# Segment products of one graph layer: sums moved from the vector engine into the matmul engine's accumulator, in five batches

## The edit

VectorE only multiplies. Each product (8 tiles, 256 numbers in each partition) goes to one of eight `term` buffers, and TensorE adds it with a float32 matmul through the identity to the columns of a PSUM tensor of all eight banks, at an offset that it reads into a register. Each batch opens the banks with a matmul of zeros and closes them with another. VectorE and ScalarE copy four banks each to `o` in SBUF, and the sum over edges of equal target follows as before. There are five batches of 8 tiles in place of two of 20, so 320 products in place of 128; the loop over paths is unrolled, the registers are loaded for two paths at a time (four values) on VectorE and for four paths on TensorE, and the coded word with its decoding is gone. The edge rows have two buffers, and the normalisation of batch b + 2 stands behind the products of batch b.

```diff
--- before.py
+++ after.py
@@ -1663,9 +1663,9 @@
                 node_groups(pe, turn, body)
 
 
-BT = ET // 2
-TERMS = 4
-BG = BT // GT
+BT = 8
+BATCHES = ET // BT
+TERMS = 8
 
 
 def path_products(nc, t, rows, edge_attr, paths, coeffs):
@@ -1680,26 +1680,34 @@
         def sem(what):
             return nc.alloc_semaphore(f"path_{what}")
 
-        h, attr, o = sb("h", [P, ET, D]), sb("attr", [P, BT, D]), sb("o", [P, BT, D])
-        term = sb("term", [P, TERMS, BT, EXT])
+        h, attr, o = sb("h", [P, ET, D]), sb("attr", [P, 2, BT, D]), sb("o", [P, SEG, BT, EXT])
+        term = sb("term", [P, TERMS, BT * EXT])
         same = sb("same", [P, 2, GT, P])
-        coef, ids, code = sb("coef", [P, PATHS]), sb("ids", [1, PATHS, 3], I32), sb("code", [1, PATHS // 2], I32)
-        code_f = sb("code_f", [1, 2, PATHS])
-        psum = [ctx.enter_context(nc.psum_tensor(f"path_ps{i}", [P, D], F32)) for i in range(8)]
+        coef, ids = sb("coef", [P, PATHS]), sb("ids", [1, PATHS, 3], I32)
+        pair_at, sum_at = sb("pair_at", [1, PATHS, 2], I32), sb("sum_at", [1, PATHS], I32)
+        nothing_row = sb("nothing_row", [1, D], BF16)
+        total = ctx.enter_context(nc.psum_tensor("path_total", [P, SEG * BT * EXT], F32))
         norm = make_norm(nc, ctx, "pathn")
-        cut = make_cut_sum(nc, ctx, 0, t.ends[0], "path_cut", psum[0])
-        consts, coded_step = sem("consts"), sem("coded_step")
-        ALL = 2 * BG
-        gathered, attr_got, scattered = [sem(f"gathered{b}") for b in range(ALL)], sem("attr_got"), sem("scattered")
-        relued, cleared, multiplied, accumulated = sem("relued"), sem("cleared"), sem("multiplied"), sem("accumulated")
-        widened, summed, copied = sem("widened"), sem("summed"), sem("copied")
+        cut = make_cut_sum(nc, ctx, 0, t.ends[0], "path_cut", total[:, 0:D])
+        consts, pairs_listed, sums_listed, blank = sem("consts"), sem("pairs_listed"), sem("sums_listed"), sem("blank")
+        gathered, attr_got, scattered = [sem(f"gathered{g}") for g in range(EG)], [sem(f"attr_got{p}") for p in range(2)], sem("scattered")
+        relued, multiplied, accumulated = sem("relued"), sem("multiplied"), sem("accumulated")
+        closed, taken_a, taken_v, widened, summed, copied = (sem(s) for s in ("closed", "taken_a", "taken_v", "widened", "summed", "copied"))
+
+        def bank(n):
+
+            return total[:, n * D:(n + 1) * D]
+
+        def o_bank(n):
+
+            return o[:, 2 * n:2 * n + 2].rearrange("p s t k -> p (s t k)")
 
         with nc.Block() as block:
             @block.sync
             def _(sp):
                 sp.dma_start(coef[:], coeffs.rearrange("(o d) -> o d", o=1).to_broadcast([P, PATHS])).then_inc(consts, 16)
                 sp.dma_start(ids[:].rearrange("o a b -> o (a b)"), paths.rearrange("(o a) b -> o (a b)", o=1)).then_inc(consts, 16)
-                for g in range(ALL):
+                for g in range(EG):
                     sp.wait_ge(copied, GT * (g + 1))
                     keep_ends(sp, cut, g, h[P - 1:P, g * GT:(g + 1) * GT, :])
                 load_kept_ends(sp, cut)
@@ -1707,123 +1715,134 @@
             @block.gpsimd
             def _(pl):
                 def gather_rows(batch):
+                    for col in range(batch * BT, (batch + 1) * BT):
+                        nc.gpsimd.indirect_dma_start(out=h[:, col, :], out_offset=None, in_=rows,
+                                                     in_offset=bass.IndirectOffsetOnAxis(ap=t.other[0][:, col:col + 1], axis=0)).then_inc(gathered[col // GT], 16)
+
+                def gather_attr(batch):
+                    if batch >= 2:
+                        pl.wait_ge(multiplied, PATHS * (batch - 1))
                     for k in range(BT):
                         col = batch * BT + k
-                        nc.gpsimd.indirect_dma_start(out=h[:, col, :], out_offset=None, in_=rows,
-                                                     in_offset=bass.IndirectOffsetOnAxis(ap=t.other[0][:, col:col + 1], axis=0)).then_inc(gathered[col // GT], 16)
-
-                def gather_attr(batch):
-                    for k in range(BT):
-                        col = batch * BT + k
-                        nc.gpsimd.indirect_dma_start(out=attr[:, k, :], out_offset=None, in_=edge_attr,
-                                                     in_offset=bass.IndirectOffsetOnAxis(ap=t.eid[0][:, col:col + 1], axis=0)).then_inc(attr_got, 16)
-
-                gather_rows(0)
-                gather_attr(0)
-                gather_rows(1)
-                pl.wait_ge(accumulated, PATHS + TERMS)
-                gather_attr(1)
-                for g in range(ALL):
-                    pl.wait_ge(gathered[g], GT * 16)
-                for batch in range(2):
-                    for k in range(BT):
-                        col = batch * BT + k
+                        nc.gpsimd.indirect_dma_start(out=attr[:, batch % 2, k, :], out_offset=None, in_=edge_attr,
+                                                     in_offset=bass.IndirectOffsetOnAxis(ap=t.eid[0][:, col:col + 1], axis=0)).then_inc(attr_got[batch % 2], 16)
+
+                def scatter(batch):
+                    for col in range(batch * BT, (batch + 1) * BT):
                         pl.wait_ge(copied, col + 1)
                         nc.gpsimd.indirect_dma_start(out=rows, out_offset=bass.IndirectOffsetOnAxis(ap=t.node[0][:, col:col + 1], axis=0),
                                                      in_=h[:, col, :], in_offset=None, compute_op=ALU.add).then_inc(scattered, 16)
+
+                for batch in range(2):
+                    gather_rows(batch)
+                    gather_attr(batch)
+                for batch in range(2, BATCHES):
+                    gather_rows(batch)
+                gather_attr(2)
+                for g in range(EG):
+                    pl.wait_ge(gathered[g], GT * 16)
+                for batch in range(BATCHES):
+                    scatter(batch)
+                    if batch + 3 < BATCHES:
+                        gather_attr(batch + 3)
                 pl.wait_ge(scattered, 16 * ET)
                 add_cut_sum(nc, pl, t, cut, rows)
 
             @block.vector
             def _(v):
                 norm_credit_vector(v, norm)
-                v.sem_inc(accumulated, TERMS)
+                nc.vector.memset(nothing_row[:], 0.0).then_inc(blank, 1)
                 v.wait_ge(consts, 32)
-
-                nc.vector.tensor_scalar(code_f[:, 0], ids[:, :, 2], float(SEG), None, ALU.mult).then_inc(coded_step, 1)
-                v.wait_ge(coded_step, 1)
-                nc.vector.tensor_tensor(code_f[:, 1], code_f[:, 0], ids[:, :, 1], ALU.add).then_inc(coded_step, 1)
-                v.wait_ge(coded_step, 2)
-                nc.vector.tensor_scalar(code_f[:, 0], code_f[:, 1], float(SEG), None, ALU.mult).then_inc(coded_step, 1)
-                v.wait_ge(coded_step, 3)
-                nc.vector.tensor_tensor(code_f[:, 1], code_f[:, 0], ids[:, :, 0], ALU.add).then_inc(coded_step, 1)
-                v.wait_ge(coded_step, 4)
-                pairs = code_f[:, 1].rearrange("o (a two) -> o a two", two=2)
-                nc.vector.tensor_scalar(code_f[:, 0, 0:PATHS // 2], pairs[:, :, 1], float(SEG ** 3), None, ALU.mult).then_inc(coded_step, 1)
-                v.wait_ge(coded_step, 5)
-                nc.vector.tensor_tensor(code[:], code_f[:, 0, 0:PATHS // 2], pairs[:, :, 0], ALU.add).then_inc(coded_step, 1)
-                v.wait_ge(coded_step, 6)
-                for batch in range(2):
-                    if batch:
-                        v.wait_ge(summed, BT)
-                    hv, av, ov = (x.rearrange("p t (s k) -> p t s k", k=EXT) for x in (h[:, batch * BT:(batch + 1) * BT, :], attr[:], o[:]))
-                    nc.vector.memset(o[:], 0.0).then_inc(cleared, 1)
-                    for b in range(BG):
-                        g = batch * BG + b
+                nc.vector.tensor_scalar(pair_at[:], ids[:, :, 0:2], float(EXT), None, ALU.mult).then_inc(pairs_listed, 1)
+                nc.vector.tensor_scalar(sum_at[:], ids[:, :, 2], float(BT * EXT), None, ALU.mult).then_inc(sums_listed, 1)
+                v.wait_ge(pairs_listed, 1)
+
+                def coefficients(batch):
+                    for g in (2 * batch, 2 * batch + 1):
                         v.wait_ge(gathered[g], GT * 16)
                         norm_statistics(nc, v, norm, h[:, g * GT:(g + 1) * GT], g, g % 2, GT)
                         norm_coefficients(nc, v, norm, g, g % 2, GT)
+
+                def products(batch):
+                    first_col = batch * BT
                     v.wait_ge(relued, BT * (batch + 1))
-                    v.wait_ge(attr_got, BT * 16 * (batch + 1))
-                    v.wait_ge(cleared, batch + 1)
-                    with v.Fori(0, PATHS // TERMS) as i:
-                        path = TERMS * i
-                        done = PATHS * batch + path
-                        third = []
-
```

(98 more changed lines are left out.)

## The computation

```python
h = jnp.maximum(_layernorm(x, axis=-1), 0.0)
# third layer, with h as x_nodes and edge_attr_512 as x_edges
x1 = x_nodes[src].reshape(-1, 16, 32)
x2 = x_edges.reshape(-1, 16, 32)
i1, i2, i3 = path_indices[:, 0], path_indices[:, 1], path_indices[:, 2]
contrib = path_coeffs[None, :, None] * x1[:, i1, :] * x2[:, i2, :]
edge_out = jnp.zeros((x2.shape[0], 16, 32)).at[:, i3, :].add(contrib)
out = jnp.zeros((n_nodes, 512)).at[dst].add(edge_out.reshape(-1, 512))
x = x + out
```

## Baseline

| | |
|---|---|
| time, median of 3 | 3440.41 us (3438.63 to 3442.98) |
| the profiled execution: time, span | 3443.94 us, 3442.2 us |
| first gather of the stage, last scatter of its tiles issued | 2320.2 us, 2722.6 us |
| products of batch one, of batch two | 2374.5 to 2497 us, 2560 to 2683 us |
| VectorE in the stage: 128 multiplies, 128 additions | 110.1 us, 104.9 us |
| VectorE in the stage: 2 clears of `o` | 17.2 us |
| one scatter of a tile on GpSimd | 1.56 us |
| one copy of a sum (128x512) out of PSUM on ScalarE | 0.59 us |

### One profiled run, no edit

How to read it: one execution, slowest core, us unless ns; L and a number is a source line. 1 busy time by engine, 2 the same in 40 slices (tenths; PEclk the granted TensorE clock), 3 DMA queues, 4 the chain that set the end, 5 groups by cost and what they waited for, 6 DMA issues and landing times. The chain is left out here.

```text
span 3442.2 us, 37063 instructions
## 1 busy us (share of the span) xinstructions
PE 2403.0 (70%) x10715; PEld 1875.0 (54%) x10715; DVE 2106.7 (61%) x4568; ACT 1204.2 (35%) x1992; POOL 983.1 (29%) x1020
## 2 busy tenths in 40 slices
PE   4475799996899995334699759980020269986888
PEld 3422688885688883332477537770000058874666
DVE  7524656555444444885588427766858167645888
ACT  2006344442333331665355421111030133443444
POOL 0133211110770002204232342316050367770000
PEclk9987899998899997557799989995565679998999
DMA  1227555552876653887677488976060566785554
GB/s 61 66 55 254 177 186 180 167 174 102 282 247 243 227 202 110 306 291 238 228 233 232 159 293 302 305 243 179 0 122 0 100 181 206 187 159 182 206 197 142
DMA packets 272491, 639.10 MB, mean 186 GB/s; under 512 B 52936, under 2 KB 56087, under 8 KB 259154
## 3 DMA queue, kind: packets, MB, share of 16 engines
q1 hardware_dynamic: 151760, 304.81, 25.6%
q0 software_dynamic: 69472, 189.41, 21.8%
q10 hardware_dynamic: 51136, 143.37, 10.8%
HBM read 383.81 MB, written 253.69 MB: 185 GB/s over the span
## 5 line engine op out<-in xcount | busy, mean ns | idle before, releaser
L1826 PE MATMUL path_ps<-path_o,path_same 128*128 128x512 f32 x80 | 41.3, 664 | 354.9 <-ACT path_same L1811 194.2
L137 PE MATMUL down_ps<-down_zh,down_wl 128*128 128x512 f32 (+1 forms) x640 | 250.7, 392 | 42.3 <-DVE down_zl L1338 42.3
L137 PE MATMUL gcn_rps<-gcn_wh,gcn_al 128*128 128x512 f32 x632 | 251.0, 397 | 10.1 <-DVE gcn_al L1568 10.0
L137 PE MATMUL up_yps<-up_ah,up_wl 128*128 128x512 f32 (+1 forms) x640 | 250.5, 391 | 1.4 <-DVE up_al L1079 1.4
L138 PE MATMUL down_ps<-down_zl,down_wh 128*128 128x512 f32 (+1 forms) x640 | 250.4, 391 | 0.0
L139 PE MATMUL down_ps<-down_zh,down_wh 128*128 128x512 f32 (+1 forms) x640 | 250.3, 391 | 0.0
L139 PE MATMUL up_yps<-up_ah,up_wh 128*128 128x512 f32 (+1 forms) x640 | 247.7, 387 | 0.0
L139 PE MATMUL gcn_rps<-gcn_wh,gcn_ah 128*128 128x512 f32 x632 | 246.7, 390 | 0.0
L138 PE MATMUL gcn_rps<-gcn_wl,gcn_ah 128*128 128x512 f32 x632 | 246.6, 390 | 0.0
L138 PE MATMUL up_yps<-up_al,up_wh 128*128 128x512 f32 (+1 forms) x640 | 245.4, 383 | 0.0
L1826 PEld LDWEIGHTS path_ps<-path_o,path_same 128*128 128x128 f32 x80 | 16.1, 212 | 379.7 <-DVE path_o L1793 346.6
(11 more groups left out here) (366 smaller groups left out, 6614.4 us busy)
## 6 DMA issues: line engine op xcount, KB each, us to landing
y<-up_y ACTq DMA_DIRECT2D x38, 1024.0 KB, 3.9
down_z<-y SPq DMA_DIRECT2D x19, 2048.0 KB
sides<-down_const SPq DMA_DIRECT2D x20, 1024.0 KB
seg_a<-gcnseg_out SPq DMA_DIRECT2D x20, 1024.0 KB, 6.1
up_x<-in_x SPq DMA_DIRECT2D x19, 1024.0 KB, 5.4
y<-down_y ACTq DMA_DIRECT2D x19, 1024.0 KB, 4.6
out_x<-in_x SPq DMA_DIRECT2D x19, 1024.0 KB, 7.8
out_u<-y SPq DMA_DIRECT2D x19, 1024.0 KB, 10.2
```

The costliest lines, as they stand in the source:

```text
L137: nc.tensor.matmul(out, wl, ah, start=first, stop=False)
L1826: nc.tensor.matmul(psum[4 * (g % 2) + k][:], same[:, g % 2, k, :], o[:, (g % BG) * GT + k, :], start=True, stop=True).then_inc(summed, 1)
```

## Expected

It took VectorE to bound the product stretches, with TensorE keeping up after the change. Savings of 40 us (products), 13 (earlier start), 17 (pauses) and 19 (scatter) sum to 89, giving 3351 us, range 3305 to 3395.

## Timing with the edit

Change in run time: +0.82%.

The kernel became slower: 3470.45 us in the median (3466.13 to 3474.96) against 3439.52 us, a ratio of 1.0082 with a 95% interval of 1.007 to 1.0095. The forecast was 3351 us, with a range of 3305 to 3395.

What follows compares the result with a forecast made beforehand.

Steps and rivals of the forecast that it cites:

- The step that failed: VectorE's product stretches: loads and register instructions cost 1.1 to 1.4 us a pair, so 320 paths take 205 us.
- the 40 us to be saved: Products on VectorE: without the additions, 320 paths take 205 us in place of 245.
- The second term: Between batches: four pauses, three with 10 us of normalising, take 46 us in place of 63, 17 saved.
- The products started: Start of the stage: products begin after 24 gathers and two normalisations, at about 2361 and not 2374, 13 us saved.
- the part behind the last product: End of the stage: 8 tiles are scattered and not 20, at 1.56 us, 19 us saved.
- The multiply of 256 numbers: VectorE's products: estimated at 0.46 us, from 0.88 us for 640 numbers and 0.74 for 512.
- TensorE's two records for a product: TensorE's additions: some 0.46 us for 256 columns, so it should keep up once its clock has risen.
- The way to the other side: TensorE stays at the lower clock: 1.1 us a path, 352 for 320, end near 3500 us; slower had chance 0.06.

## Review

### Why the prediction was wrong

**The main cause.** The change made the kernel 0.8% slower because VectorE's instruction stream, not its data path, set the pace of the products, and most of that stream was bounds checks. For each pair of paths it loads four segment offsets and compares and asserts each one; a check takes 0.28 us, so four of them take 1.13 us of the 1.81 us that a pair needs, while the two multiplies need 0.88. The kernel before had 64 such checks, one for a coded word, and it mostly hid them and its decoding behind multiplies and additions of 640 numbers. The changed one has 640, in front of multiplies of 256 numbers. With the checks on VectorE left out, and nothing else changed, the ratio to the kernel before was 0.973 (0.9689 to 0.977), where the change as it stands has 1.0082; with those on TensorE left out too it was 0.965 (0.9613 to 0.9686). From the first product to the last these kernels took 242 and 225 us and not 373.

**The step that failed: "1.1 to 1.4 us for a pair, so I take 0.64 us for a path: 320 paths are 205 us".** This was the price of the register instructions for two paths, whose multiplies alone were put at 0.92 us. The five product stretches took 300 us, 0.91 to 1.02 us for a path. The price counted the load (0.30 us predicted, 0.34 measured) and the addresses (one or two steps of 0.18 us for each multiply, measured one of 0.09) but not the checks on the loaded values, 1.13 us. The trace of before had them, 64 assertions and the comparisons before them, one for each load; loading four values at a time brings four. By the prediction's own figures a pair comes to 0.66 to 1.02 us, and it doesn't say what fills the rest up to 1.4. Against its 245 us for the products before, the 40 us to be saved became 55 lost: 95 of the 119 us by which the forecast missed. About 5 of these 95 are another thing: at the head of the fifth batch, whose pause has no normalising, VectorE had filled all eight buffers before TensorE had opened its banks again, and stood still for 5.2 us.

**The second term: four pauses of 46 us in all.** They took 72.7 us (22.2, 22.3, 23.2 and 5.0), 10 more than the 63 us that the prediction counted for the single pause before, not 17 less. The price of the normalising was right on VectorE; the order on ScalarE wasn't read. The square root of the next batch stood behind eight copies of sums, and VectorE waited 6.5 to 7.5 us for it in each of three pauses. With the normalising put ahead of those copies this wait fell to 0.4 us, the three pauses to 15.7 to 15.9 us, and the ratio to 1.0052 (1.0039 to 1.0066). This term was some 27 us too small: 20 by that order, the rest because a pause took 5.0 us without normalising and nearly 16 with it, where 4 and 14 had been counted.

**What was right.** The products started 15 us earlier (13 forecast), and the part behind the last product was 19 us shorter (19 forecast): the next stage's first gather came 60.9 us after the start of VectorE's last loop instruction and not 80.3. The multiply of 256 numbers was put at 0.46 us and took 0.48, and 0.44 back to back. TensorE's two records for a product, put at 0.46 us together, followed each other every 0.21 us. The sum nearly closes: 15 and 19 saved, 55 and 10 lost, some 30 us more. From its first gather to that of the next stage the stage took 472.2 us and not 442.8, and the kernel 30.9 us more.

**The way to the other side.** A slower kernel had a chance of 0.06, and the way named was a TensorE left at its lower clock, with an end near 3500 us. The measured 3470 us are nearer to this than to the forecast, but by another way: the granted clock was 0.95 in the first product stretch, on the upper level (2.4 GHz) nearly all the time. And with TensorE's register work taken away altogether, by columns fixed in the program (its sums are then others), the ratio was 1.0084 (1.0056 to 1.0111), unmoved, though the profile puts 154 us of VectorE's idle time down to the matmuls. What the profile names there was the last semaphore event before each multiply, not what held it, but for the one stop of 5.2 us in the fifth batch.

**Were more batches a mistake?** Not together with the move of the additions; no run takes the two apart. With its segments fixed in the program (its products are then others) the kernel before became 47 us faster (ratio 0.9864, 0.9837 to 0.9892), so the loads, checks and decoding cost it that much for 128 paths. The changed kernel has 320, and becomes some 149 us faster with only the checks gone ((1.0082 - 0.965) x 3440). Still carrying its loads and addresses, it was then faster than the kernel before without loads, checks and decoding. Moving the additions to TensorE in five batches pays here once the stream isn't the bound.

### What to carry to other kernels

Where an address comes from a register, price the instruction stream of the engine beside its data path: load, check and address steps for each data instruction, from the queue's records in the trace, and multiply by how often the new tiling repeats them. Cutting a data instruction below the stream's time for it saved nothing here: multiplies of 0.48 us came every 0.91 us or more. Before believing a releaser, look at whether the queue of the waiting engine had a gap at all: in the rhythm of the products it had nearly none, and one of 5.2 us where the wait was real.

### What the runs showed of the hardware

A register load of four int32 values from SBUF takes little more than one of a single value: 344 ns in the median against 305 ns. The Trainium skill ("DMA: Bandwidth & Descriptors", Latency and other measured facts) gives a floor of about 600 ns for `tensor_load`; these runs show medians of 305 and 344 ns for values in SBUF, and the measurement decides.

The same comparison of a loaded value with two bounds takes 186 ns on VectorE's stream and 148 ns on TensorE's, the assertion 23 and 18 ns: a ratio of 1.26 and 1.28. The Trainium skill ("Advanced Engine Details and Errata", Clock Domains) has the sequencer of VectorE at 0.96 GHz and that of TensorE at 1.2 GHz, a ratio of 1.25. By that rule, the trace agrees.

TensorE's register steps passed largely beside its matmuls. With VectorE unchecked and TensorE still checked a path took 0.48 us, although TensorE's load, checks and address alone are 0.29 us for a path (0.33 / 4 + 0.148 + 0.018 + 0.04) and its two weight loads 0.19 us each. Two float32 operations on VectorE without register work between them also overlap: 0.88 and 0.82 us passed in 1.55 us.
